# Third-layer weights coded early in the first half, kept in DRAM, and loaded coded

### What does this kernel compute?

```python
xn = layernorm(x)                                   # x: 16384 x 1024
attn = _L0_attn_ref(xn, ...)                        # projections, phases, chunked cumsum, @ Wo
h = concat([xn, -xn], -1)                           # 2048 features
h = relu(s0 * (h @ where(k0, 1, -1))) * 2           # k0: 2048 x 4096, bool
h = relu(s1 * (h @ where(k1, 1, -1))) * 2           # k1: 4096 x 4096, bool
ffn = s2 * (h @ where(k2, 1, -1))                   # k2: 4096 x 1024, bool
out = x + attn + ffn
```

### What does the change do?

The first half codes the 16 second-layer pairs as before, and GpSimd stores each coded tile to a DRAM tensor `cw_d`. The four third-layer pairs are coded beside second-layer pairs 1 to 8, from raw bits loaded into the part of `h2` that is not written yet, into tiles in the same place, and stored as well. From the first third-layer pair on (pair 16 of 40), the weights are loaded coded from `cw_d`, 7 x 256 KB for each pair, each tile when its slot is free, and TensorE waits for that load in place of the coding. A slot is coded again only when its store is done. GpSimd's wait ahead of its first accumulator add of a half is now on the operand differences.

```diff
+CODED = NPAIR["l1"]
+ALL = len(PAIRS) // 2
+CODE_ORDER = ("P1", "P2", "P5", "P6", "P3", "P7", "P4")
 
 
 def wo_order():
...
+    cw_d = nc.dram_tensor("cw_d", [ALL, 7, 128, 2048], FP8, kind="Internal").ap()
...
+    raw2 = [sb(f"raw2_{i}", [128, 32, 128], U8, O_XN + 49152 + 4096 * i) for i in range(2)]
+    wp2 = {p: sb(f"w2_{p}", [128, 16, 128], FP8, O_XN + 16384 + 2048 * i) for i, p in enumerate(PRODUCTS)}
...
                     layer0(gr, m)
             for prod in PRODUCTS:
                 key = (layer, gr, i, prod)
-                e.wait_ge(r_w8[prod], j + 1)
+                if j < CODED:
+                    e.wait_ge(r_w8[prod], j + 1)
+                else:
+                    e.wait_ge(d_cw[prod], 16 * (j - CODED + 1))
                 ps = take(e, key)
                 for kc in range(16):
                     if i == 0 and layer == "l1" and prod == "P1" and kc == 0:
...
                 e.wait_ge(r_acc, 32)
             copy_out(key + ("P1",), su, 1.0 if layer == "l1" else tcol("fin"))
             copy_out(key + ("P3",), s3, 1.0 if layer == "l1" else tcol("fin"))
+            if j == 8:
+                for p in PRODUCTS:
+                    e.wait_ge(d_cs2[p], 16 * NPAIR["l2"])
             if j == 0:
                 e.wait_ge(d_acc[0], 64)
                 e.wait_ge(d_acc[1], 64)
...
         def slot_free(j, prod):
             if j:
                 full(e, PAIRS[j - 1] + (prod,))
+                e.wait_ge(d_cs[prod], 16 * j)
...
                             saturate=False).then_inc(r_w8["P3"], 1)
+
+        b11, b12, b21, b22 = [words(raw2[k // 2][:, 16 * (k % 2):16 * (k % 2) + 16, :]) for k in range(4)]
+        w2 = {p: words(wp2[p][:]) for p in wp2}
+
+        def code_two_2(q, prod, s_, t_, n, last):
+            e.tensor_tensor(w2[prod], s_, t_, op=ALU.bitwise_xor).then_inc(r_bits2, 1)
+            e.wait_ge(r_bits2, 4 * q + n + 1)
+            e.scalar_tensor_tensor(w2[prod], t_, 1, w2[prod], op0=ALU.logical_shift_left,
+                                   op1=ALU.bitwise_or).then_inc(r_bits2, 1)
+            e.wait_ge(r_bits2, 4 * q + n + 2)
+            e.tensor_scalar(w2[prod], w2[prod], 6, last, op0=ALU.logical_shift_left,
+                            op1=ALU.bitwise_xor).then_inc(r_w2[prod], 1)
+
+        def code_l2_a(q):
+
+            if q == 0:
+                e.wait_ge(d_xs, 16)
+            else:
+                for p in PRODUCTS:
+                    e.wait_ge(d_cs2[p], 16 * q)
+            e.wait_ge(d_raw2[0], 16 * (q + 1))
+            e.wait_ge(d_raw2[1], 16 * (q + 1))
+            e.tensor_scalar(w2["P1"], b11, 7, PM1, op0=ALU.logical_shift_left,
+                            op1=ALU.bitwise_xor).then_inc(r_w2["P1"], 1)
+            e.tensor_scalar(w2["P2"], b12, 7, PM1, op0=ALU.logical_shift_left,
+                            op1=ALU.bitwise_xor).then_inc(r_w2["P2"], 1)
+            code_two_2(q, "P5", b21, b22, 0, SUM)
+            e.wait_ge(r_w2["P5"], q + 1)
+            e.wait_ge(r_w2["P2"], q + 1)
+            e.tensor_tensor(wp2["P6"][:], wp2["P5"][:], wp2["P1"][:], op=ALU.subtract,
+                            saturate=False).then_inc(r_w2["P6"], 1)
+            e.wait_ge(r_w2["P6"], q + 1)
+            e.tensor_tensor(wp2["P3"][:], wp2["P2"][:], wp2["P6"][:], op=ALU.subtract,
+                            saturate=False).then_inc(r_w2["P3"], 1)
+
+        def code_l2_b(q):
+
+            code_two_2(q, "P7", b11, b21, 2, 0)
+            e.tensor_scalar(w2["P4"], b22, 7, MP1, op0=ALU.logical_shift_left,
+                            op1=ALU.bitwise_xor).then_inc(r_w2["P4"], 1)
 
         def blocks(layer, k):
             h = hid[layer]
...
             n = 8 * gr + 2 * i
-            more = j + 1 < len(PAIRS)
+            more = j + 1 < CODED
             if i == 0:
                 if layer == "l2":
                     operand_1("l2", gr, 15)
...
                 operand_1("l2", gr, i - 1)
+            if j in (1, 3, 5, 7):
+                code_l2_a(j // 2)
+            if j in (2, 4, 6):
+                code_l2_b(j // 2 - 1)
             plus(key + ("P6",), su, su).then_inc(drained[U[key + ("P6",)][1]], 1)
             emptied(e, key + ("P6",))
             plus(key + ("P5",), sw, su).then_inc(r_v, 1)
...
                 code_minus_a22(j + 1)
+            if j == 7:
+                code_l2_b(3)
...
 
-        for layer, gr, i in PAIRS:
+        def store_coded(j, prods):
+            for p in prods:
+                e.wait_ge(r_w8[p], j + 1)
+                e.dma_start(cw_d[j, PRODUCTS.index(p)], wp8[p][:].rearrange("p k n -> p (k n)")).then_inc(d_cs[p], 16)
+
+        def store_l2(q, prods):
+            for p in prods:
+                e.wait_ge(r_w2[p], q + 1)
+                e.dma_start(cw_d[CODED + q, PRODUCTS.index(p)], wp2[p][:].rearrange("p k n -> p (k n)")).then_inc(d_cs2[p], 16)
+
+        store_coded(0, CODE_ORDER)
+        for j, (layer, gr, i) in enumerate(PAIRS):
             if layer == "l2":
                 if i == 0:
 
-                    e.wait_ge(r_w8["P3"], PAIR_N[layer, gr, i] + 2)
+                    e.wait_ge(r_T[4], 16 * (2 * gr + 1) + 16)
                 add_x(8 * gr + 2 * i)
                 add_x(8 * gr + 2 * i + 1)
+            if j + 1 < CODED:
+                store_coded(j + 1, CODE_ORDER[:3])
+                if j in (1, 3, 5, 7):
+                    store_l2(j // 2, CODE_ORDER[:5])
+                if j in (2, 4, 6):
+                    store_l2(j // 2 - 1, CODE_ORDER[5:])
+                store_coded(j + 1, CODE_ORDER[3:])
+                if j == 7:
+                    store_l2(3, CODE_ORDER[5:])
 
     def sp_prog(e):
         e.dma_start(ident[:], ident_d).then_inc(d_ident, 16)
...
 
+        def load_coded(j):
+            if j == CODED:
+
+                e.wait_ge(r_w8["P3"], CODED)
+            for p in PRODUCTS:
+                full(e, PAIRS[j - 1] + (p,))
+                if j == CODED:
+                    e.wait_ge(d_cs[p], 16 * CODED)
+                    e.wait_ge(d_cs2[p], 16 * NPAIR["l2"])
+                e.dma_start(wp8[p][:].rearrange("p k n -> p (k n)"), cw_d[j % ALL, PRODUCTS.index(p)]).then_inc(d_cw[p], 16)
+
         def load_acc(gr, i, k):
             n, m = 8 * gr + 2 * i + k, i + 4 * k
             rows, ts = slice(m * 128, m * 128 + 128), slice(gr * GT, gr * GT + GT)
...
         for h in range(8):
             store_acc(h)
         for j, (layer, gr, i) in enumerate(PAIRS):
-            if j + 1 < len(PAIRS):
+            if j + 1 < CODED:
                 load_bits(j + 1, 0)
                 load_bits(j + 1, 1)
+            if j in (0, 2, 4, 6):
+                if j == 0:
+                    for h in range(2):
+                        e.wait_ge(d_acc[h], 64)
+                else:
+                    e.wait_ge(r_w2["P7"], j // 2)
+                    e.wait_ge(r_w2["P4"], j // 2)
+                for part in range(2):
+                    e.dma_start(raw2[part][:].rearrange("p k n -> p (k n)"),
+                                k2_d[j // 2 + NPAIR["l2"] * part]).then_inc(d_raw2[part], 16)
...
                         e.dma_start(xnb[:], xs_d).then_inc(d_xnb, 16)
                         for n in range(32, 35):
                             load_k0(n)
+            if CODED <= j + 1 < len(PAIRS) and (layer, i) != ("l1", 0):
+                load_coded(j + 1)
+            if layer == "l2":
 
                 if i + 1 < NPAIR["l2"]:
                     load_acc(gr, i + 1, 0)
...
             if (layer, gr, i) == ("l1", 1, 0):
                 for n in range(35, 64):
                     load_k0(n)
+                load_coded(j + 1)
 
     with nc.Block() as block:
         block.tensor(pe_prog)
```

More of the change, by code:

```diff
@@ L315, in build @@
     r_bits = sem("r_bits")
+    d_raw2 = [sem(f"d_raw2_{i}") for i in range(2)]
+    r_w2 = {p: sem(f"r_w2{p}") for p in PRODUCTS}
+    r_bits2 = sem("r_bits2")
+    d_cs2 = {p: sem(f"d_cs2{p}") for p in PRODUCTS}
+    d_cs = {p: sem(f"d_cs{p}") for p in PRODUCTS}
+    d_cw = {p: sem(f"d_cw{p}") for p in PRODUCTS}
     r_T = {t: sem(f"r_T{t}") for t in (1, 2, 3, 4)}
```

### Where does the old version spend its time?

How to read it: one execution, slowest core, us unless ns; L and a number is a source line. 1 busy time by engine, 2 the same in 40 slices (tenths; PEclk the granted TensorE clock), 3 DMA queues, 4 the chain that set the end, 5 groups by cost and what they waited for, 6 DMA issues and landing times.

```text
span 1599.3 us, 21422 instructions; the slowest of 8 cores (1580.7 to 1599.3 us)
## 1 busy us (share of the span) xinstructions
PE 1520.8 (95%) x7184; PEld 687.5 (43%) x7184; DVE 1054.1 (66%) x1544; ACT 458.0 (29%) x567; POOL 68.0 (4%) x54
## 2 busy tenths in 40 slices
PE   4999999999999999999999887999999999999987
PEld 2444444444443444444444333444444444444433
DVE  6137888998888565565567786346665565565976
ACT  3217888888311111111111001331111111111000
POOL 2000000000000000000000230000000000000131
PEclk9999999999999999999999988999999999999998
DMA  7933114121240110110114634220110110111352
GB/s 199 178 80 93 34 40 87 40 53 47 106 157 29 53 52 29 53 44 37 53 40 145 165 119 151 74 73 1 53 52 28 53 46 35 53 42 39 107 185 104
DMA packets 48971, 121.04 MB, mean 76 GB/s; under 512 B 5344, under 2 KB 21856, under 8 KB 48480
## 3 DMA queue, kind: packets, MB, share of 16 engines
q1 hardware_dynamic: 41664, 96.58, 18.8%
q0 software_dynamic: 4896, 14.69, 5.7%
q10 hardware_dynamic: 2304, 8.39, 1.6%
HBM read 115.45 MB, written 18.87 MB: 84 GB/s over the span
## 4 chain that ended last, share of the span: by engine, by line
PE 72%; DVE 13%; issue 7%; DMA 5%; ACT 2%; DVEq 1%; SPq 0%; POOL 0%; ACTq 0%; POOLq 0%
PE ps L489 48%; PE ps L359 11%; PE ps L431 6%; PE ps L438 2%; PE ps L388 2%; PE ps L396 2%; DMA raw<-k2t 2%; DVE accb L974 2%; DVE w_P L900 1%; DVE l_T L943 1%; DMA wv<-w_v 1%; PE ps L378 1%; DVE w_P L870 1%; DVE po L837 1%; DVE w_P L868 1%
## 5 line engine op out<-in xcount | busy, mean ns | idle before, releaser
L489 PE MATMUL ps<-h_sb,w_P 128*128 128x512 f16 x2560 | 565.0, 381 | 20.9 <-DVE w_P L904 19.5
L489 PE MATMUL ps<-l_T,w_P 128*128 128x512 f16 x1920 | 428.6, 379 | 3.4 <-DVE l_T L943 2.8
L489 PEld LDWEIGHTS ps<-h_sb,w_P 128*128 128x128 fp8e4 x2560 | 251.0, 98 | 328.1 <-issue 31.4
L489 PEld LDWEIGHTS ps<-l_T,w_P 128*128 128x128 fp8e4 x1920 | 187.5, 98 | 238.5 <-issue 19.9
L868 DVE TENSOR_TENSOR w_P<-raw 128x512 int32<-128x512 int32 x40 | 27.6, 691 | 172.6 <-PE ps L489 156.0
L359 PE MATMUL ps<-xn_again,w 128*128 128x512 f16 x512 | 112.1, 382 | 10.9 <-DVE sum_u L969 10.9
L431 PE MATMUL ps<-xn_sb,kq_sb 128*128 128x512 f16 x512 | 118.1, 385 | 1.3 <-issue 1.3
L495 ACT ACTIVATE h_sb<-ps,tcols_sb 128x1024 f16<-128x1024 f32 (+1 forms) x72 | 73.0, 1016 | 115.1 <-PE ps L359 94.8
L904 DVE TENSOR_TENSOR w_P<-w_P,w_P 128x2048 fp8e4<-128x2048 fp8e4 x40 | 99.5, 2488 | 6.9 <-DVE w_P L900 6.8
L664 ACT ACTIVATE h_sb<-sum,tcols_sb 128x512 f16<-128x512 f32 x32 | 23.1, 722 | 272.2 <-DVE sum L1008 272.2
L1064 POOL TENSOR_TENSOR accb<-accb,xr 128x1024 f32<-128x1024 f32 x16 | 48.0, 3007 | 1168.8 <-DVE w_P L904 1096.2
(11 more groups left out here) (113 smaller groups left out, 1342.9 us busy)
## 6 DMA issues: line engine op xcount, KB each, us to landing
raw<-k1t SPq DMA_DIRECT2D x64, 512.0 KB, 4.2
xt<-x_tm SPq DMA_DIRECT2D x16, 512.0 KB, 7.1
k0r<-k0t SPq DMA_DIRECT2D x64, 128.0 KB, 2.1
k0r<-k0b SPq DMA_DIRECT2D x64, 128.0 KB, 2.3
acc_d<-ob SPq DMA_DIRECT2D x8, 1024.0 KB, 4.2
raw<-k2t SPq DMA_DIRECT2D x16, 512.0 KB, 4.7
accb<-acc_d SPq DMA_DIRECT2D x16, 512.0 KB, 6.8
xr<-x_fm SPq DMA_DIRECT2D x16, 512.0 KB, 6.9
```

The lines of the kernel that those rows point to most:

```text
L489: mm = e.matmul(ps, lhsT=wp8[prod][:, kc, :], rhs=operand(layer, prod, kc), start=(kc == 0), stop=(kc == 15))
```

### How long did it take before?

| what | before |
|---|---|
| median of 3 runs (lowest to highest) | 1669.03 us (1596.88 to 1700.9) |
| the profiled execution's own time | 1600.86 us |
| its span on the slowest core | 1599.3 us |
| TensorE / VectorE / ScalarE / GpSimd busy, share of the span | 95% / 66% / 29% / 4% |
| mean granted TensorE clock, slowest core | 0.985 |
| DMA moved | 121.04 MB, 76 GB/s on average |

### Did it help?

Change in run time: -1.3%.

The changed kernel takes 1575.87 us (median of 20 runs) against 1599.74 us before (20 runs). It is 0.9866 with a 95% interval of 0.9834 to 0.9899, so 1.3% faster, some 22 us.

A forecast was written before the change was run, and what follows sets the result against it. TensorE was taken to set the pace wherever fed, with the third layers short because of VectorE's work. Terms: 34 + 5 - 6 - 3 = 30 us off 1596.9 us, giving 1567 us, range 1548 to 1640.

The forecast's parts named there:

- more than 2% faster: Whole kernel: time falls by over 2% against the kernel before; chance 0.47.
- within 2%: Whole kernel: time stays inside 2% of the kernel before, either way; chance 0.43.
- the late loads: Third layer: raw bits loaded late, in between VectorE's other work there; named without a size of their own.
- the 39 us: Third layers: four slices lack 160 matmuls, 34 us at 24 us for 113; slices beside them an estimated 5 us.
- the give-back: First half, four pairs: third-layer coding ahead of P6's drain delays the next pair's P3 weights, some 6 us lost.
- even spread: First half: each of the four pairs with the new coding costs TensorE 1 to 2 us.
- Three microseconds at the change to the second half: Change to the second half's first layer: about 3 us stay, since VectorE's last drain is still waited for.
- Inside the second half its coding cost nothing: Second half's second layer: taking the coding out frees VectorE, which is not on the path, so nothing is gained.
- The slower outcome: All 24 pairs loaded coded wait some 3 us for weights: 72 us more, 1639 us; slower had chance 0.10.
- the new coding's second subtraction: First half, four pairs: second fp8 subtraction of the third layer's coding takes 2.49 us.

### Why the prediction came out right, and which term was too large

The forecast was 1567 us, 30 us or 1.9% off; measured were 1575.87 us against 1599.74, ratio 0.9866, some 22 us off. The direction held. The time also lies in the stated range, 1548 to 1640 us, but that is 92 us wide and holds the unchanged kernel's time too, so it tested little. The largest chance, 0.47, went to more than 2% faster, though the forecast's own sum came to less; the outcome, within 2%, had 0.43.

**The main cause of the gain** is that the third-layer pairs no longer wait for weights that VectorE codes from raw bits as they are needed. On the slowest core TensorE had waited 10.4 us for them in the first half and 9.1 in the second; in the changed kernel none of these waits is left. Two parts are shown on the kernel before. Leaving out only the third layer's raw-bit loads took it from 1596.3 to 1581.6 us; leaving out loads and coding took it to 1568.7. The loads and the coding fed on each other: one buffer of raw bits was free only when the pair before was coded, so a late coding made a late load and that a later coding. The forecast counted both parts in one sum, by matmuls missing from time slices, and spoke of the coding with the late loads only in passing; the loads are half of it. The other half need not be the coding's own length alone. The run without loads and coding also let GpSimd's adds start sooner and took VectorE's subtractions out of their way (see the last section), and the granted clock, 0.79 in two slices of 24 us before, rose where TensorE no longer stood. What each of these made was not tried by itself.

**The term that was mis-sized** is the 39 us taken for the matmuls that the third layers lacked (34 counted in four slices of 24 us, 5 estimated for those beside them). They were read on the slowest core of one execution, and for that core they hold: its second and third layers took 516.7 us in the first half and 499.6 in the second, against 494.0 and 485.0 on average in the changed kernel with the new coding left out, 37 us less. But the mean of the eight cores before was 510.7 and 496.4, only 28 us more than that: the slowest core had waited longest for the weights, 10.4 us in the first half where the others waited 3.2 to 9.1. And the execution whose slices were counted took 1600.86 us, while the sum was taken off 1596.9. With the new coding left out, the changed kernel shows what the rest of the change brings: 1565.7 us, some 31 us off, and 30.1 us less in the stages on average, where the forecast's terms without the give-back made 36 (34 + 5 - 3).

**The give-back**, what the third layer's new place beside four second-layer pairs costs the first half, was forecast as 6 us, because that coding stands ahead of a drain and makes the weights of the next pair's product P3 late, by 1 to 2 us in each. The sum held: the first half's second and third layers take 500.2 us with that coding and 494.0 without, 6.2 us, and with the same coding put behind the next pair's subtractions 495.1, at a time of 1568.1 us. The place costs, and hardly the work. Its even spread did not hold: the first of the four pairs made TensorE wait 2.3 to 3.7 us, the others at most 2.8 and mostly under 1.2.

**Three microseconds at the change to the second half** were forecast to stay. TensorE's wait there for VectorE's last drain fell from 10.9 us on the slowest core to 1.0 on every core. With the second layer still coded on VectorE and only the third layer's coding gone, 5.3 us of that wait stayed and the first layer took 113.5 us against 110.3: here coding the second layer in the second half did cost, about 4 us with what precedes it (494.9 + 113.5 against 494.0 + 110.3). Inside the second half its coding cost nothing, as forecast: 485.0 us with and without.

**Not forecast** was a wait for pair 17's coded weights, up to 4.3 us in the changed kernel: 2 MB of normalised input, the first layer's weights, accumulator blocks and the coded tiles are all loaded around pair 16 to 17. Putting the 2 MB on another queue left a wait on all eight cores, 4.5 us at most, though the tiles were then issued sooner; that points to the bytes of that stretch, and neither spreading them in time nor issuing the tiles first was tried. On the slowest core the clock fell in that wait, and the 64 matmuls behind it took 16.27 us in place of 13.98. The four cores that waited took 499.0 to 505.8 us for the first half's second and third layers, the four that did not 495.6 to 501.0: the wait bears on which core ends last, which no run shows by itself. The slower outcome, 3 us of waiting for every coded pair, did not come: 485.0 us for 20 pairs in the second half is 24.2 us for each, and no wait for a load is in it.

### What carries over to other kernels?

Read a shortfall on several cores before it becomes a term of the sum; here the slowest core showed 9 us more than the mean (516.7 + 499.6 against 510.7 + 496.4). Work that is moved into idle time of an engine must go behind what the next stage of the critical engine waits for, not just into a pair that has room: the same coding, some 8 us in each of four pairs, cost 6 us ahead of a drain and about 1 us, no more than two executions differ by, behind the next weights. And where a load waits for a buffer that the same late engine frees, the load and the work are one loop, whose cost neither row shows alone.

### What did the runs show of the hardware?

VectorE's two-input instructions in SBUF got slower while GpSimd added. GpSimd's adds, then VectorE, in the kernel before (core 5; start, duration):

```profile
890.78 5.10 POOL L1064 TENSOR_TENSOR accb<-accb,xr 128x1024 f32<-128x1024 f32 x2 [536.88 <-DVE w_P L904]
898.24 2.79 POOL L1064 TENSOR_TENSOR accb<-accb,xr 128x1024 f32<-128x1024 f32 x1 [2.35 <-DMA xr<-x_fm]
...
919.11 7.63 POOL L1064 TENSOR_TENSOR accb<-accb,xr 128x1024 f32<-128x1024 f32 x2 [15.33 <-DMA xr<-x_fm]
```

```profile
891.06 0.75 DVE L969 SCALAR_TENSOR_TENSOR sum_w<-ps,tcols_sb,sum_u 128x512 f32<-128x512 f32 x1 [0.24 <-DVE sum_u L969]
891.73 1.95 DVE L868 TENSOR_TENSOR w_P<-raw,raw 128x512 int32<-128x512 int32 x1
893.78 2.65 DVE L870 SCALAR_TENSOR_TENSOR w_P<-raw,w_P 128x512 int32<-128x512 int32 x1
...
898.74 2.83 DVE L974 TENSOR_TENSOR accb<-accb,sum_w 128x512 f32<-128x512 f32 x1
...
920.37 4.17 DVE L904 TENSOR_TENSOR w_P<-w_P,w_P 128x2048 fp8e4<-128x2048 fp8e4 x1 [0.17 <-DVE w_P L900]
...
928.86 0.68 DVE L868 TENSOR_TENSOR w_P<-raw,raw 128x512 int32<-128x512 int32 x1
...
932.05 0.68 DVE L974 TENSOR_TENSOR accb<-accb,sum_w 128x512 f32<-128x512 f32 x1
```

The same two instructions (L868 and L974) took 1.95 and 2.83 us beside an add and 0.68 with GpSimd idle, while a drain that reads PSUM and one SBUF tensor kept its 0.75. The Trainium skill's page "SBUF — State Buffer", section "Who interferes with whom", says that a VectorE instruction with two SBUF inputs contends with a GpSimd instruction that reads SBUF and that the one coming second blocks; these rows agree. It reached the instruction that TensorE waited for, the fp8 subtraction for P3's weights (L904), which takes 2.29 us by itself and here 4.17; TensorE went on right behind it:

```profile
924.80 9.10 PE L489 MATMUL ps<-h_sb,w_P 128*128 128x512 f16 x32 [9.36 <-DVE w_P L904]
```

Four of that core's 40 took 4.17 to 4.49 us, which is why their mean was 2488 ns before and 2292 after; the forecast had taken that mean for the new coding's second subtraction too, which took 2.29 us, and 26 of 320 did on the eight cores. How much of the third layer's old shortfall this made was not tried by itself.

After TensorE stood still, its granted clock was lower. In the changed kernel (core 2) it stood from some 889 us, waiting for pair 17's weights, and went on at 893.07. A window behind that wait (stretch, busy us of TensorE, its weight loads, VectorE, ScalarE and GpSimd, each with its instructions, then the clock, the DMA share and GB/s):

```profile
893.00:897.60 4.60, 4.53 (x11) 1.61 (x12) 0.00 (x0) 0.00 (x0) 0.00 (x0) 0.50 0.97 281
```

The clock was 0.50 there, the lower of its two levels (1.2 and 2.4 GHz), and 1.00 from 897.8 to 902 us. So the 0.88 of the slice from 892 to 916 us is a mean of both. The 64 matmuls from 893.07 us took 16.27 us where as many of pair 16 had taken 13.98, so the 4.26 us wait cost some 2.3 us more.
